# Expert feed-forward of a two-layer vision transformer: 16-bit halves split on GpSimd before the transposes, sorted rows 192 wide

### Which function is being tuned?

```python
def _L0_ffn_ref(x, Wg, bg, W1, b1, W2, b2):
    gate_logits = jnp.einsum('bte,en->btn', x, Wg) + bg
    top = jnp.argmax(gate_logits, axis=-1)
    h = jax.nn.gelu(jnp.einsum('bte,neh->nbth', x, W1) + b1[:, None, None, :], approximate=False)
    y = jnp.einsum('nbth,nhe->nbte', h, W2) + b2[:, None, None, :]
    onehot = jax.nn.one_hot(top, N_EXP, dtype=x.dtype)
    return jnp.einsum('nbte,btn->bte', y, onehot)
...
h = _layernorm(h + _L0_attn_ref(...))
h = _layernorm(h + _L0_ffn_ref(h, ...))      # N_EXP = 4, 192 -> 768 -> 192
h = _layernorm(h + _L1_attn_ref(...))
h = _layernorm(h + _L1_ffn_ref(...))
```

### Which lines change?

In `expert_ffn`, GpSimd casts the token rows to 16 bits and subtracts for the low halves before the transposes; TensorE transposes nine 16-bit blocks instead of six 32-bit ones; ScalarE copies the result out of PSUM, and VectorE has no part in it. GpSimd handles chunk t + 1 in the body of t. The output of the second product lies in one PSUM tile with one semaphore step for all three blocks, and VectorE adds the residual in one operation. `grouped` and the tiles that hold its rows are 192 wide, so loads and stores of a chunk are one DMA each. The same goes for `route`. The diff, cut:

```diff
-    xtok = [sb(n_(f"xtok{i}"), [P, CT, 256], F32) for i in range(RING)]
+    xtok = [sb(n_(f"xtok{i}"), [P, CT, E], F32) for i in range(RING)]
...
-                    sp.dma_start(xtok[i][:, :, 0:E], view(src_d, n)).then_inc(loaded[i], 16)
-                    sp.dma_start(xtok[i][:, :, E:256], view(src_d, n)[:, :, EA:E]).then_inc(loaded[i], 16)
+                    sp.dma_start(xtok[i][:, :, :], view(src_d, n)).then_inc(loaded[i], 16)
...
-def expert_ffn(nc, NC, NB, src_d, dst_d, place_d, places, W, table, ident, sem, sb, pb):
+def expert_ffn(nc, NC, NB, src_d, dst_d, place_d, places, W, table, ident16, sem, sb, pb):
     LAG = 2
     FRONT = 3
     SL = KD
     n_ = lambda s: f"x_{s}"
     w1h, w1l, w2h, w2l = W["w1h"], W["w1l"], W["w2h"], W["w2l"]
-    xtok = [sb(n_(f"xtok{i}"), [P, CT, 256], F32) for i in range(2)]
-    xh = [sb(n_(f"xh{i}"), [P, 2, CHUNK], F16) for i in range(2)]
-    xl = [sb(n_(f"xl{i}"), [P, CHUNK], F16) for i in range(2)]
+    xtok = [sb(n_(f"xtok{i}"), [P, CT, E], F32) for i in range(2)]
+    xsp = sb(n_("xsp"), [P, CT, 2 * E], F16)
+    xs = [sb(n_(f"xs{i}"), [P, 3, CHUNK], F16) for i in range(2)]
+    settle = sb(n_("settle"), [1, 2], F32)
...
-    Y = [pb(n_(f"Y{i}"), [P, E], F32) for i in range(CT)]
-    X = [pb(n_(f"X{i}"), [P, CHUNK], F32) for i in range(2)]
+    Y = pb(n_("Y"), [P, CT, 512], F32)
+    X = [pb(n_(f"X{i}"), [P, 512], F32) for i in range(2)]
...
+    halves_of = lambda bank, a: bank[:, 0:CHUNK].bitcast(F16).rearrange("p (a t) -> p a t", a=2)[:, a, :]
+
     def run(eng, body):
-        run_steps(eng, NC, body)
+
+        def shifted(t, i, front, core, tail):
+            if not isinstance(t, int) or t >= 0:
+                body(t, i, front, core, tail)
+        run_steps(eng, NC, shifted)
     with nc.Block() as block:
         @block.sync
         def _(sp):
+            def load(t, i):
+                sp.dma_start(xtok[i][:, :, :].bitcast(I32), rows_of(sp, src_d, t)).then_inc(loaded[i], 16)
+
             def body(t, i, front, core, tail):
                 j = 1 - i
                 if front:
-                    here = rows_of(sp, src_d, t + 1)
                     wait(sp, xres_ready, t)
-                    sp.dma_start(xtok[j][:, :, :].bitcast(I32), here).then_inc(loaded[j], 16)
+                    load(t + 1, j)
                 if tail:
                     there = rows_of(sp, dst_d, t - 1)
                     sp.wait_ge(h_ready, CT * t)
-                    sp.dma_start(there[:, :, 0:E], hout[j][:, :, :].bitcast(I32)).then_inc(stored[j], 16)
-                    sp.dma_start(there[:, :, E:256], hout[j][:, :, EA:E].bitcast(I32)).then_inc(stored[j], 16)
-
+                    sp.dma_start(there, hout[j][:, :, :].bitcast(I32)).then_inc(stored[j], 16)
+
+            load(0, 0)
             run(sp, body)
             for i in range(2):
-                sp.wait_ge(stored[i], 32 * ((NC + 1 - i) // 2))
+                sp.wait_ge(stored[i], 16 * ((NC + 1 - i) // 2))
         @block.tensor
         def _(pe):
             def up(t, i, n, e):
                 wait(pe, gelu_done, t * SL + n - 1)
                 if n == 0:
-                    pe.wait_ge(xl_ready, 2 * t + 2)
+                    pe.wait_ge(xs_ready, 2 * t + 2)
                 cols = bass.ds(e * (KD * P) + n * P, P)
                 out = U[n % 2][:, :]
-                nc.tensor.matmul(out, w1h[:, 0, cols], xh[i][:, 0, :], start=True, stop=False)
-                nc.tensor.matmul(out, w1h[:, 0, cols], xl[i][:, :], start=False, stop=False)
-                nc.tensor.matmul(out, w1l[:, 0, cols], xh[i][:, 0, :], start=False, stop=False)
-                nc.tensor.matmul(out, w1h[:, 1, cols], xh[i][:, 1, :], start=False, stop=False)
-                nc.tensor.matmul(out, w1l[:, 1, cols], xh[i][:, 1, :], start=False, stop=True).then_inc(up_done, 1)
+                for m, tile in ((0, 0), (2, 0), (1, 1)):
+                    nc.tensor.matmul(out, w1h[:, tile, cols], xs[i][:, m, :], start=m == 0, stop=False)
+                for m in range(2):
+                    ins = nc.tensor.matmul(out, w1l[:, m, cols], xs[i][:, m, :], start=False, stop=m == 1)
+                ins.then_inc(up_done, 1)
             def down(t, n, e):
                 pe.wait_ge(hl_ready, t * SL + n + 1)
                 row = lambda w: w[:, bass.ds(e * KD + n, 1), :].rearrange("p a f -> p (a f)")
                 for c in range(CT):
                     tok = slice(c * P, c * P + P)
-                    if n == 0:
-                        wait(pe, y_read, CT * t - CT + c + 1)
-                    nc.tensor.matmul(Y[c][:, :], hi[:, tok], row(w2h), start=n == 0, stop=False)
-                    nc.tensor.matmul(Y[c][:, :], hi[:, tok], row(w2l), start=False, stop=False)
-                    ins = nc.tensor.matmul(Y[c][:, :], lo[:, tok], row(w2h), start=False, stop=n == KD - 1)
-                    if n == KD - 1:
-                        ins.then_inc(y_done, 1)
-                    elif c == CT - 1:
-                        ins.then_inc(down_done, 1)
+                    if n == 0 and c == 0:
+                        wait(pe, y_read, t)
+                    y = Y[:, c, 0:E]
+                    nc.tensor.matmul(y, hi[:, tok], row(w2h), start=n == 0, stop=False)
+                    nc.tensor.matmul(y, hi[:, tok], row(w2l), start=False, stop=False)
+                    ins = nc.tensor.matmul(y, lo[:, tok], row(w2h), start=False, stop=n == KD - 1)
+                ins.then_inc(y_done if n == KD - 1 else down_done, 1)
             def transposes(t, i):
-                pe.wait_ge(loaded[i], loads_until(t, i))
-                for a in range(2):
-                    wait(pe, xl_ready, 2 * (t - 1) + a + 1)
+                pe.wait_ge(xsp_ready, t + 1)
+                wait(pe, xs_ready, 2 * t)
+                for m in range(3):
                     for c in range(CT):
-                        ins = nc.tensor.transpose(X[a][:, c * P:c * P + P], xtok[i][:, c, a * EA:a * EA + P],
-                                                  ident[:, :])
-                    ins.then_inc(xT_done, 1)
+                        ins = nc.tensor.transpose(halves_of(X[m // 2], m % 2)[:, c * P:c * P + P],
+                                                  xsp[:, c, m * P:m * P + P], ident16[:, :])
+                    if m:
+                        ins.then_inc(xT_done, 1)
             def body(t, i, front, core, tail):
                 j = 1 - i
...
-            def split(t, i):
-                for a in range(2):
-                    act.wait_ge(xT_done, 2 * t + a + 1)
-                    nc.scalar.activation(xh[i][:, a, :], X[a][:, :], ACT.Copy).then_inc(xh_ready, 1)
+            def transposed(t, i):
+                act.wait_ge(xT_done, 2 * t + 1)
+                nc.scalar.activation(xs[i][:, 0:2, :], X[0][:, 0:CHUNK].bitcast(F16).rearrange("p (a t) -> p a t", a=2),
+                                     ACT.Copy).then_inc(xs_ready, 1)
+                act.wait_ge(xT_done, 2 * t + 2)
+                nc.scalar.activation(xs[i][:, 2, :], halves_of(X[1], 0), ACT.Copy).then_inc(xs_ready, 1)
...
                     nc.scalar.activation(hh[n % 3][:, :], hid[n % 2][:, :], ACT.Copy).then_inc(hh_ready, 1)
                     if n == FRONT and front:
-                        split(t + 1, j)
+                        transposed(t + 1, j)
...
         @block.vector
         def _(dve):
-            def split(t, i):
-                dve.wait_ge(xh_ready, 2 * t + 1)
-                nc.vector.tensor_tensor(xl[i][:, :], X[0][:, :], xh[i][:, 0, :], ALU.subtract).then_inc(xl_ready, 1)
-                dve.wait_ge(xh_ready, 2 * t + 2)
-                nc.vector.tensor_tensor(xh[i][EB:P, 1, :], X[1][EB:P, :], xh[i][EB:P, 1, :],
-                                        ALU.subtract).then_inc(xl_ready, 1)
-
             def body(t, i, front, core, tail):
                 j = 1 - i
                 for n in range(SL if core else LAG + 3):
...
-                    if n == FRONT and front:
-                        split(t + 1, j)
                     if tail and n == LAG:
                         stats(t - 1)
                     if tail and n == LAG + 2:
             def combine(t, i):
                 wait(dve, h_ready, CT * t)
                 dve.wait_ge(xres_ready, t + 1)
+                dve.wait_ge(y_done, t + 1)
+                nc.vector.tensor_tensor(acc[:, :, :], Y[:, :, 0:E], xres[i][:, :, :], ALU.add).then_inc(y_read, 1)
+
+            def stats(t):
+                dve.wait_ge(y_read, t + 1)
                 for c in range(CT):
-                    dve.wait_ge(y_done, CT * t + c + 1)
-                    nc.vector.tensor_tensor(acc[:, c, :], Y[c][:, :], xres[i][:, c, :], ALU.add).then_inc(y_read, 1)
-
-            def stats(t):
-                for c in range(CT):
-                    dve.wait_ge(y_read, CT * t + c + 1)
                     nc.vector.bn_stats(st6[:, c, :], acc[:, c, :]).then_inc(st_ready, 1)
                 dve.wait_ge(st_ready, NS * t + CT)
```

(84 more changed lines are left out.)

### What did one profiled run look like?

How to read it: one execution, slowest core, us unless ns; L and a number is a source line. 1 busy time by engine, 2 the same in 40 slices (tenths; PEclk the granted TensorE clock), 3 DMA queues, 4 the chain that set the end, 5 groups by cost and what they waited for, 6 DMA issues and landing times. The chain is left out here.

```text
span 3488.6 us, 118319 instructions
## 1 busy us (share of the span) xinstructions
PE 3035.0 (87%) x42671; PEld 2294.1 (66%) x42672; DVE 2523.3 (72%) x6127; ACT 2154.7 (62%) x3872; POOL 1690.0 (48%) x2304
## 2 busy tenths in 40 slices
PE   3999999999996969998588888888888888788887
PEld 2777777777776947776366666666666666566666
DVE  3777777777773446666477777777777777588888
ACT  3777777777763246666366666666666666565655
POOL 1666666666665722222355555555555555333332
PEclk9999999999995579999699999999999999899999
DMA  4111111111113632222000000000000000011111
GB/s 179 39 50 52 49 46 52 51 44 52 52 31 105 187 88 72 72 71 65 17 19 20 17 16 16 20 16 16 16 20 16 16 18 20 22 48 54 48 47 50
DMA packets 181370, 164.99 MB, mean 47 GB/s; under 512 B 70622, under 2 KB 165697, under 8 KB 180769
## 3 DMA queue, kind: packets, MB, share of 16 engines
q1 hardware_dynamic: 153374, 132.24, 12.9%
q0 software_dynamic: 14992, 25.98, 2.5%
q10 hardware_dynamic: 12915, 5.56, 0.6%
HBM read 104.62 MB, written 59.13 MB: 47 GB/s over the span
## 5 line engine op out<-in xcount | busy, mean ns | idle before, releaser
L684 DVE TENSOR_REDUCE a_nmax<-a_F 69x2 f16<-69x786 f32 (+3 forms) x1152 | 1104.6, 979 | 352.1 <-PE a_F L487 200.2
L588 ACT ACTIVATE a_p<-a_S 128x788 f32<-128x788 f32 (+2 forms) x1152 | 884.8, 821 | 243.9 <-PE a_S L443 236.1
L397 PE MATMUL a_F<-a_xs,sb_attn_hi 128*128 128x197 f16 x2313 | 420.2, 266 | 11.7 <-DVE a_nmax L684 5.0
L748 POOL TENSOR_TENSOR a_settle<-a_settle 1x1 f32<-1x1 f32 x577 | 105.8, 183 | 635.4 <-DVE a_otok L698 255.1
L458 PE MATMUL a_F<-a_p,a_v 128*32 128x197 f32 (+1 forms) x6144 | 359.4, 350 | 0.2 <-DVE a_xtok L651 0.2
L397 PE MATMUL a_F<-a_xs,sb_attn_lo 128*128 128x197 f16 x1542 | 354.6, 265 | 0.0
L487 PE MATMUL a_F<-a_kq 32*128 32x197 f16 (+1 forms) x1536 | 210.6, 269 | 93.0 <-DVE a_nmax L684 62.0
L397 PEld LDWEIGHTS a_F<-a_xs,sb_attn_hi 128*128 128x128 f16 x2313 | 234.5, 103 | 67.1 <-issue 30.0
L821 POOL TENSOR_SCALAR a_h<-a_r,a_mv,a_rstd 128x192 f32<-128x192 f32 (+1 forms) x256 | 266.9, 1043 | 0.1
L487 PEld LDWEIGHTS a_F<-a_kq 32*128 32x128 f16 (+1 forms) x1536 | 82.1, 99 | 254.1 <-DVE a_nmax L684 134.8
L809 POOL TENSOR_TENSOR a_xres<-a_xtok,sb_bo 128x384 f32<-128x384 f32 x128 | 128.3, 1002 | 246.4 <-DVE a_r L705 246.4
(11 more groups left out here) (249 smaller groups left out, 8876.7 us busy)
## 6 DMA issues: line engine op xcount, KB each, us to landing
a_patch<-xp SPq DMA_DIRECT2D x64, 591.0 KB, 3.8
x_xtok<-grouped SPq DMA_DIRECT2D x36, 384.0 KB, 3.3
h<-a_h SPq DMA_DIRECT2D x128, 96.0 KB
grouped<-x_h SPq DMA_DIRECT2D x36, 288.0 KB, 2.3
rt_xtok<-h SPq DMA_DIRECT2D x33, 288.0 KB, 3.1
f_xtok<-h SPq DMA_DIRECT2D x33, 288.0 KB, 3.1
out<-f_h SPq DMA_DIRECT2D x33, 288.0 KB, 2.4
h<-a_h SPq DMA_DIRECT2D x128, 51.8 KB
```

What stands on the lines that cost most here:

```text
L397: ins = nc.tensor.matmul(out, l, rr, start=n == 0, stop=n == len(pairs) - 1, skip_group_check=True)
L588: ins = nc.scalar.activation(probs[(k * U + idx) % SETS][kt][0:m, :, :], S[0:m, :, kt * NT:kt * NT + NT], ACT.Exp, scale=scale)
L684: ins = nc.vector.tensor_reduce(out=dst, in_=src, op=ALU.max, axis=AX.X, negate=True)
```

### How long did it take before?

| what | value |
|---|---|
| median of the runs | 3493.39 us |
| the profiled execution's own time | 3490.41 us |
| its span | 3488.6 us |
| mean granted TensorE clock | 0.933 of full |
| busy share PE, DVE, ACT, POOL | 87%, 72%, 62%, 48% |
| expert stage, 1300 to 1400 us: PE, DVE, ACT, POOL busy | 92.96, 65.85, 66.77, 22.71 us of 100, clock 1.00 |
| transposes of `expert_ffn` (L1625) in 1300 to 1600 us | 162, first start 1305.3, last 1593.6 |
| routing stage, 1160 to 1180 us: PE busy | 19.98 us of 20, clock 0.50 |
| zero fill of `grouped` (`rt_zero`), 21 DMAs | issued over 13.33 us from 1229.12 |
| load of a chunk in `expert_ffn` | 384.0 KB, 3.3 us from issue to landing (median) |
| its two stores | 288.0 KB, 2.3 us; 96.0 KB, 2.2 us |
| `a_settle` on POOL, 1x1 | 183 ns |
| `x_xres` on POOL, 128x576 | 1403 ns |

### What did the forecast say?

The prediction took the expert stage to be paced by a load-to-store ring, not TensorE. Net +1.64 us a chunk times 34 gave about +56 us, less 3 us for zero fill: 3548 us, range 3522 to 3578.

### Faster or slower?

The edit cost 1.7% of the run time.

| | time, us | ratio to before, 95% interval |
|---|---|---|
| before | 3493.21 (3488.94 to 3494.44) | |
| changed | 3548.68 (3547.84 to 3553.71) | 1.0166, 1.0154 to 1.0178 |

The change makes the kernel slower by 55.5 us. The profiled execution took 3547.84 us, its span 3546.0 us against 3488.6 before.

A forecast was written before the change was run, and what follows sets the result against it.

The forecast's parts named there:

- a ring of waits: Expert stage: load, transposes, normalised rows, store, next load follow one another in a loop that sets about 11.06 us a chunk.
- TensorE was not the bound: Expert stage, before the change: transposes waited for the load in all 27 chunks of the stretch, 18.1 us together.
- The load comes no earlier: SyncE's queue: order of load and store stays, so the load gains only the dropped store; only GpSimd's reading moves ahead.
- The split adds 2.55 us a chunk: Between landing and transposes: GpSimd's cast 0.74, subtractions 0.46 and 0.92, settling 0.18, plus two hand-overs.
- The rest of the ring: Savings per expert chunk: second store 0.56 us, smaller load perhaps 0.2, nine 16-bit transposes instead of six 32-bit perhaps 0.15.
- The clock: TensorE: more idle may cost some granted clock, 0 to 10 us more, below the sum's other doubts.
- Work beside the ring: Expert stage: work taken from VectorE and the joined combine lie off the pacing loop; no size given.
- smaller zero fill: Routing stage, held by TensorE at half clock: only its zero fill shrinks, -3 us.
- The way to a faster kernel: Expert stage: early load and fast split end the transposes' wait, saving 0.67 and some 0.2 us a chunk; about 3465 us; faster 0.07.

### Why was the prediction right, and which of its terms were off?

3548 us were predicted, 3548.68 measured; the range was 3522 to 3578. The main cause of the slowdown is the one named: GpSimd's split of the rows was put into a ring of waits that already set the pace. Each load stands on SyncE's queue behind the store of an earlier chunk, that store waits for normalised rows, and those rows come out of steps that wait for the transposes of the load before. A chunk took 11.07 us before and 12.80 us after. With the load issued one chunk earlier, ahead of that store, and all the new work kept, the changed kernel fell from 55.5 us above the kernel before to 8.5 us below it. With GpSimd's two subtractions left out and the load where it was, it fell to 3.0 us below it.

**TensorE was not the bound, in spite of 93% busy.** Right. In all 27 chunks between 1300 and 1600 us the transposes waited for their load. With the load issued one chunk earlier in the kernel before, that wait vanished and the time fell by 26.2 us, to 10.19 us a chunk.

**The load comes no earlier.** Right. GpSimd now works on the rows one chunk ahead, but in the queue their load still follows the same store. It is issued 1.67 us after the (first) store instead of 2.28, the second store being gone; only GpSimd's use of the data moved up, and GpSimd then waited for it, 184.0 us in 300 us of the stage.

**The split adds 2.55 us a chunk.** It measured 2.64. The parts differ more than the sum: the cast of 576 columns took 0.65 us instead of 0.74, the subtraction of 192 columns 0.74 instead of 0.46, the one of 384 columns 0.91 instead of 0.92.

**The rest of the ring gives back 0.91 us.** The second store was put at 0.56 and measured 0.61 (2.28 to 1.67 us); the smaller load at 0.2, measured 0.38 (3.38 to 3.00); the transposes and what follows at 0.15, measured 0.20 (5.41 to 5.21). Together 1.19, so an undisturbed chunk is longer by 1.45 us, not 1.64. This term was undersized by 0.28 us a chunk, some 9 us in all.

**The clock, put at 0 to 10 us and nearly left out of the sum.** It cost 9.4 us, at the end of what was allowed, and made up for the term before it. In seven of the stage's chunks the granted clock fell to its lower level after TensorE's pause, as from 1.00 to 0.66 in a window of 5 us around the end of a wait of 2.06 us, and the leg behind the transposes took up to 6.85 us instead of 5.21; the seven together took 9.4 us more. The clock was 1.00 from 1300 to 1600 us in the kernel before, whose transposes waited at most 1.0 us. The Trainium skill, "TensorE: Matmul & The Clock Gate", section "Part 1: The HAM clock gate", says that the default state is the throttled one and that activity releases it. The trace agrees in the expert stage. In the routing stage no release is seen: from 1160 to 1180 us of the kernel before the clock was 0.50, though TensorE's records fill 19.98 of the 20 us.

**Why the number came so close.** In part by luck. The sum took +1.64 us a chunk times 34. The pipeline showed +1.77 us a chunk over the 32 steps from the fourth transposes to the last, about 1.45 of it in undisturbed chunks and nearly all the rest by the clock, and the way from the first transposes to the fourth was 1.3 us shorter: 55 us in the stage against the 56 of the sum. Two errors of opposite signs, in the ring's gain and in the clock, cancelled there.

**Work beside the ring costs nothing.** Right for the change as made, wrong as a general price. With the load issued one chunk earlier in both kernels, the one with the new work was slower by 17.7 us, although its transposes take 0.68 us a chunk instead of 0.87. Its TensorE waited 0.34 us in each chunk for the joined combine: one operation that can only start when all three blocks are done, and which must end before the next chunk's first block. That the joined form is what costs most of the 17.7 us is read from that wait and was not tried by itself.

**Outside the stage.** The prediction gave back 3 us by the smaller zero fill of the sorted rows. Its 21 DMAs were issued over 12.60 us instead of 13.33, so that step was worth 0.7 us. The expert stage's first transposes did come 4.2 us earlier, and the time from the first gather of the second attention to the end grew by 5.1 us. Neither can be laid to the change: the kernel before with its load alone moved, the same outside the expert stage, had its first transposes 4.0 us earlier (1245.9 against 1249.9) and took 1821.1 us from that gather to the end, where before it was 1815.1 and in the changed kernel 1820.2.

**The way to a faster kernel.** The prediction allowed for it if the load landed so early and the split ran so fast that the transposes no longer waited. The load did land 0.38 us sooner, but behind the 2.64 us of the split the transposes waited 1.73 us a chunk (0.67 before).

The 192 wide rows alone made the kernel faster by 24.7 us, by the same ring: less issue and less load, until the transposes' wait was nearly used up (4.0 us left in 300, where it had been 18.1).

### What carries over to other kernels?

When nearly every use of a buffer waits for its DMA although the transfer is short, look at what stands ahead of it on the issuing queue: a load behind a store that waits for results closes a ring, and an operation put between landing and first use is then paid for in every turn of the ring. Break the ring first, by issuing the load one chunk earlier, before that store; here that was worth 26 us in the old kernel and 64 us in the new one, and only then can work be moved to an idle engine at the price of its side effects. Follow the program order of each queue, not the description of a change, to see whether a load comes earlier.

### What did the runs show of the hardware?

GpSimd and VectorE lengthened each other's operations in pairs. VectorE's `x_hl` took at most 605 ns in the stretch before, and 0.99 us in a chunk of the changed kernel where it began 0.08 us into GpSimd's cast; GpSimd's 192 wide subtraction ranged from 546 to 885 ns. With the load issued one chunk earlier, the split fell on VectorE's normalisation instead, and its mean went from 373 to 645 ns:

```profile
L1721 DVE TENSOR_SCALAR x_h<-x_acc,x_mv,x_rstd 128x192 f32<-128x192 f32 x84 | 49.8, 645 | 0.0
```

The Trainium skill, "SBUF — State Buffer", section "Who interferes with whom", describes this: the two engines share one pair of ports, held as an exclusive lock by whichever operation came first, and a VectorE operation with two SBUF inputs, as `x_hl` is, meets any GpSimd operation that reads SBUF. The trace agrees in the main: an operation of 0.56 us that starts 0.08 us into a GpSimd cast of 0.65 us ends 0.99 us later; waiting for the whole rest of the cast first would have made it 1.13 (0.57 + 0.56).

The step from store to load on SyncE took 1.30 and about 2.02 us by turns in the changed kernel. The hardware loop holds two chunks, so one turn in two crosses its edge; that this is where the 0.72 us goes fits the alternation and was not tried by itself.
